# A graph layer's rotations: light groups two to a turn, the last heavy group applied between them

### What does this kernel compute?

```python
def _build_mat(rots, idx_i, idx_j, ndim):
    def step(mat, t):
        i, j, theta = t
        c = jnp.cos(theta)
        s = jnp.sin(theta)
        ri = mat[i]
        rj = mat[j]
        mat = mat.at[i].set(c * ri - s * rj)
        mat = mat.at[j].set(s * ri + c * rj)
        return (mat, None)
    mat0 = jnp.eye(ndim, dtype=rots.dtype)
    mat, _ = jax.lax.scan(step, mat0, (idx_i, idx_j, rots))
    return mat.T
...
    x = x + _L0_gnn_ref(_layernorm(x, axis=-1), edge_weight, src, dst)
    x = x + _L0_ffn_ref(_layernorm(x, axis=-1)[None], ...)[0]
```

### What does the change do?

Two light groups make a turn of the loop, and `hot`, `decay`, `share` and `light` have two buffers each. Targets are marked at the head of a group for the group after it; decoding, folding and the search for indices run one group further ahead, with a second index buffer (`later_*`) whose gather alternates with the first. The share scan reads its start from the other buffer, and the carry of `kept` is copied by ScalarE. One block of the last heavy group is applied in the first light group and one in each of the groups 3, 4 and 5 (counted from 0). The number of light groups is five plus two to a turn: with seven, the loop runs once.

```diff
-    LIGHT_ENDS = 4
+    LIGHT_SINGLE = 5
...
-        hot = v["carve"](4 * GB * D, P, GB, D)
...
+        hot = [v["carve"]((4 + k) * ROOM, P, GB, D) for k in range(2)]
+        decay = [v["carve"]((6 + k) * ROOM, P, K2, GB * P) for k in range(2)]
+        share = [v["carve"]((8 + k) * ROOM, P, K2, GB * P) for k in range(2)]
...
+        def applied(q, ahead):
+            if isinstance(q, int):
+                return [0]
+            return [GB - ahead] if 0 < ahead < GB else []
+
+        def light_groups(engine, m, turn, chain_of=None, links=0):
+            turn(0, 0, 4)
+            with engine.Fori(0, m) as pair:
...
+                turn(pair, 1, 4)
+                turn(pair + 1, 0, 4)
...
+            turn(m, 1, 3)
+            turn(m + 1, 0, 2)
+            turn(m + 1, 1, 1)
+            turn(m + 2, 0, 0)
```

On GpSimd:

```diff
+            def light_turn(q, k, ahead):
+                if ahead > 2:
+                    gather_terms(q * 2 + n + (k + 3))
+                if ahead > 3:
+                    if k == 0:
+                        gather_d(q + n + 3)
+                    else:
+                        gather_later(q + 1)
+
             gather_terms(n + 2)
-            gather_d(n + 3)
...
+            gather_later(0)
+            light_groups(pool, m, light_turn)
```

On VectorE:

```diff
+            def light_turn(q, k, ahead):
+                j = q * 2 + k
+                if ahead > 0:
+                    mark_targets(1 - k)
...
+                    dve.wait_ge(carried, j)
+                keep_rows(j, k, 1).then_inc(kept_ready, 1)
+                keep_rows(j, k, 0)
...
+                dve.wait_ge(before_done, j + 1)
+                dve.tensor_tensor(scaled[:, :], light[k][:, 1, :], before_ps, ALU.mult).then_inc(scaled_ready, 1)
+                if ahead > 1:
+                    c.mark(decode_begin(j + n + 2))
...
+                if ahead > 2:
+                    if k == 0:
+                        dve.wait_ge(later_gathered, q * (16 * GB) + 16 * GB)
+                        c.mark(dve.tensor_tensor(term_f[:, :], later_index_f[:, :], later_d[:, :], ALU.add))
+                    else:
+                        dve.wait_ge(d_gathered, (q + n) * (16 * GB) + 3 * (16 * GB))
+                        c.mark(dve.tensor_tensor(term_f[:, :], index_f[:, :], gathered_d[:, :], ALU.add))
...
+                share_rows(j, k, 1)
+                share_rows(j, k, 0)
```

On VectorE, ahead of the light groups:

```diff
+            fold_end(0)
+            mark_targets(0)
+            link(decode_begin(n + 1))
...
+            link(find_term(n + 2))
+            find_term_end()
```

On ScalarE:

```diff
+            def light_turn(q, k, ahead):
+                j = q * 2 + k
+                if ahead > 0:
+                    decay_diagonals(j + 1, 1 - k)
+                    copy_decay(j + 1, 1 - k, 1)
                 share_diagonals(j)
                 if ahead > 0:
...
+                    copy_decay(j + 1, 1 - k, 0)
+                for block_of in applied(q, ahead):
+                    for slot in range(3 * block_of, 3 * block_of + 3):
+                        copy_applied(n, slot, at_once=True)
```

On TensorE:

```diff
+            def light_turn(q, k, ahead):
+                j = q * 2 + k
+                if ahead > 0:
+                    decay_products(j + 1, 1 - k, 1)
                 kept_so_far(j)
...
                 if ahead > 0:
...
+                    decay_products(j + 1, 1 - k, 0)
+                for block_of in applied(q, ahead):
+                    apply(n, 3 * block_of, at_once=True)
+                share_products(j, k)
+                for block_of in applied(q, ahead):
+                    apply(n, 3 * block_of + 1, at_once=True)
+                    apply(n, 3 * block_of + 2, at_once=True)
...
             pe.wait_ge(t_copied, n * UP + 1)
-            for slot in range(2 * UP):
-                apply(n, slot, at_once=True)
```

More of the change, by code:

```diff
@@ L618, in rotations_phase @@
         m_sb = sb("m_sb", [P, K2, D])
-        hot = v["carve"](4 * GB * D, P, GB, D)
[L622 to L629, removed]
+        ROOM = GB * D
+        assert K2 * GB * P == ROOM and 11 * ROOM + K2 * (GB * P + 1) <= v["HELD"] and K2 * D <= ROOM
+        hot = [v["carve"]((4 + k) * ROOM, P, GB, D) for k in range(2)]
+        decay = [v["carve"]((6 + k) * ROOM, P, K2, GB * P) for k in range(2)]
+        share = [v["carve"]((8 + k) * ROOM, P, K2, GB * P) for k in range(2)]
+        decay_diag = v["carve"](10 * ROOM, P, GB, P)
+        share_diag = v["carve"](10 * ROOM + GB * P, P, GB, P)
+        kept = v["carve"](11 * ROOM, P, K2, GB * P + 1)
+        turned_m = v["carve"](0, P, K2, D)
+        later_index_f = sb("later_index_f", [P, GB])
+        later_index_i = sb("later_index_i", [P, GB], I32)
+        later_d = sb("later_d", [P, GB], I32)
+        light = [sb(f"light{k}", [P, 2, GB]) for k in range(2)]
         spill = sb("spill", [P, GB])
         scaled = sb("scaled", [P, GB])
-        share_before = sb("share_before", [P, K2])
         nothing = sb("nothing", [P, 1])
@@ L671, in groups, with light_pairs @@
             return engine.value_load(groups_i[0:1, 0:1], min_val=1, max_val=MAX_GROUPS)
-        def light_turns(engine):
+        def light_pairs(engine):
             return engine.value_load(groups_i[0:1, 1:2], min_val=1, max_val=MAX_GROUPS)
+        def applied(q, ahead):
[5 more added lines that the diff above has]
+            with engine.Fori(0, m) as pair:
+                if chain_of is not None:
+                    assert chain_of.n == links, chain_of.n
+                    chain_of.loop(pair, 2 * links)
+                turn(pair, 1, 4)
+                turn(pair + 1, 0, 4)
+                if chain_of is not None:
+                    assert chain_of.n == chain_of.per, chain_of.n
+            if chain_of is not None:
+                chain_of.close(m)
+            turn(m, 1, 3)
+            turn(m + 1, 0, 2)
+            turn(m + 1, 1, 1)
+            turn(m + 2, 0, 0)
         def level_columns(a, level, side):
@@ L775, in _, with gather_later @@
                 gather_d(i + 3)
-            m = light_turns(pool)
-            gather_terms(n + 2)
-            gather_d(n + 3)
[L780 to L784, removed]
+            m = light_pairs(pool)
+            def gather_later(j):
+                pool.wait_ge(later_ready, j + 1)
+                pool.sem_inc(gathers_begun, 1)
+                for b in range(GB):
+                    pool.indirect_dma_start(
+                        out=later_d[:, b:b + 1], out_offset=None, in_=d_table[:, :],
+                        in_offset=bass.IndirectOffsetOnAxis(ap=later_index_i[:, b:b + 1], axis=0)
+                    ).then_inc(later_gathered, 16)
+            def light_turn(q, k, ahead):
[6 more added lines that the diff above has]
+                        gather_later(q + 1)
+            gather_terms(n + 2)
+            gather_later(0)
+            light_groups(pool, m, light_turn)
+            pool.wait_ge(raw_gathered, (m * 2 + n) * (16 * GB) + 5 * 16 * GB)
             pool.wait_ge(d_gathered, (m + n) * (16 * GB) + 3 * 16 * GB)
+            pool.wait_ge(later_gathered, m * (16 * GB) + 16 * GB)
         @block.vector
@@ L895, in vectors_rows, with fold_begin @@
                                                 vt_other[:, b, :], ALU.mult, ALU.add)
[L897 to L903, removed]
+            def fold_begin():
+                return dve.scalar_tensor_tensor(spill[:, :], fresh[:, TARGET, :], float(LAST), fresh[:, AT_OTHER, :],
+                                                ALU.is_equal, ALU.mult)
@@ L904, in fold_light, with fold_end, mark_targets @@
+            def fold_end(k):
+                dve.tensor_tensor(light[k][:, 0, :], fresh[:, AT_TARGET, :], spill[:, :], ALU.add)
+                dve.tensor_tensor(light[k][:, 1, :], fresh[:, AT_OTHER, :], spill[:, :],
                                   ALU.subtract).then_inc(light_ready, 1)
-            def mark_targets():
+            def mark_targets(k):
                 for b in range(GB):
-                    last = dve.tensor_scalar(hot[:, b, :], iota_row[:, :], fresh[:, TARGET, b:b + 1], None,
+                    last = dve.tensor_scalar(hot[k][:, b, :], iota_row[:, :], fresh[:, TARGET, b:b + 1], None,
@@ L917, in keep_rows, with share_rows @@
                                               ALU.mult, ALU.add)
-            def share_rows(j, h):
+            def share_rows(j, k, h):
                 dve.wait_ge(share_done, j * K2 + (K2 - h))
[L922 to L931, removed]
-                if ahead > 2:
[L933 to L941, removed]
+                dve.tensor_tensor_scan(share[k][:, h, :], decay[k][:, h, :], share_ps[h],
+                                       share[1 - k][:, h, GB * P - 1:GB * P], ALU.mult, ALU.add).then_inc(shared, 1)
@@ new lines, in light_turn @@
+            def light_turn(q, k, ahead):
+                j = q * 2 + k
+                if ahead > 0:
+                    mark_targets(1 - k)
+                if not (isinstance(j, int) and j == 0):
+                    dve.wait_ge(carried, j)
```

(146 more changed lines are left out.)

24 lines of the change are left out of this document (11 added, 13 removed).

### Where does the old version spend its time?

One profiled execution on the slowest core, in us unless ns is written; L12 is line 12 of the kernel. 1 busy time (PEld: TensorE's weight loads), 2 busy tenths in 40 slices (PEclk: granted clock), 3 DMA queues, 4 the chain that ended last, 5 costly groups with the idle time before them and its releaser, 6 DMA issues. The chain is left out here.

```text
span 653.7 us, 9219 instructions
## 1 busy us (share of the span) xinstructions
PE 501.8 (77%) x2079; PEld 346.9 (53%) x2079; DVE 432.4 (66%) x1135; ACT 257.3 (39%) x828; POOL 257.0 (39%) x277
## 2 busy tenths in 40 slices
PE   0724501489676666658999999999999997899997
PEld 0403400357546565534665665655655654688886
DVE  7999984786606777557878778778778855222222
ACT  0302500256612323304555545545545544433332
POOL 2000006586405566013454454465455451694000
PEclk9865955599955667758999999999999999899999
DMA  9954210000000000000000000000000000022222
GB/s 260 251 88 155 54 52 1 1 3 1 1 1 1 1 1 3 0 0 2 0 2 0 0 0 0 0 0 0 0 0 0 0 0 2 24 74 74 74 75 71
DMA packets 12280, 20.74 MB, mean 32 GB/s; under 512 B 3981, under 2 KB 10871, under 8 KB 12011
## 3 DMA queue, kind: packets, MB, share of 16 engines
q1 hardware_dynamic: 9428, 20.42, 11.5%
q0 software_dynamic: 2304, 0.10, 0.5%
q10 hardware_dynamic: 528, 0.00, 0.0%
HBM read 9.87 MB, written 10.65 MB: 31 GB/s over the span
## 5 line engine op out<-in xcount | busy, mean ns | idle before, releaser
L1645 PE MATMUL logit_ps<-wxs,normed_t 128*125 128x512 f32 x200 | 90.2, 593 | 3.0 <-ACT normed_t L1604 3.0
L1661 PE MATMUL zt_ps<-weights,normed 125*128 125x512 f32 x200 | 90.0, 593 | 0.0
L1878 PE MATMUL sum_ps<-q_sb,here 128*125 128x256 f32 x400 | 88.1, 384 | 2.0 <-ACT here L1858 2.0
L1878 PEld LDWEIGHTS sum_ps<-q_sb,here 128*125 128x125 f32 x400 | 76.0, 190 | 14.1 <-ACT here L1858 2.4
L1460 POOL TENSOR_TENSOR logits<-logits,top 125x512 f32<-125x512 f32 x50 | 52.1, 1043 | 42.3 <-DVE top L1532 42.3
L1456 POOL TENSOR_TENSOR deviation<-deviation,minus_half 125x4 f32 (+1 forms) x26 | 26.2, 1009 | 107.7 <-DVE deviation L1515 107.7
L1892 DVE TENSOR_TENSOR done<-sum_ps,x_sb 125x256 f32<-125x256 f32 x50 | 21.2, 425 | 70.3 <-DMA out_x<-done 52.4
L1645 PEld LDWEIGHTS logit_ps<-wxs,normed_t 128*125 128x125 f32 x200 | 37.3, 187 | 50.9 <-issue 49.9
L1661 PEld LDWEIGHTS zt_ps<-weights,normed 125*128 125x128 f32 x200 | 36.1, 190 | 35.8 <-issue 35.8
L1587 ACT ACTIVATE logits<-logits 125x512 f32<-125x512 f32 x50 | 31.5, 630 | 56.5 <-POOL logits L1460 56.4
L1623 PE MATMUL rotated_ps<-mat_t,x_t 128*125 128x256 f32 x200 | 51.0, 401 | 3.5 <-DVE deviation L1515 3.5
(11 more groups left out here) (280 smaller groups left out, 904.9 us busy)
## 6 DMA issues: line engine op xcount, KB each, us to landing
out_x<-done SPq DMA_DIRECT2D x50, 125.0 KB
x_sb<-in_x SPq DMA_DIRECT2D x1, 5600.0 KB
term_table<-wt_sb SPq DMA_DIRECT2D x1, 2975.0 KB
d_table<-wt_sb SPq DMA_DIRECT2D x1, 743.8 KB
x_sb<-in_x SPq DMA_DIRECT2D x1, 650.0 KB
gathered_d<-d_table,index_i POOLq DMA_INDIRECT x36, 2.5
raw<-term_table,term_i POOLq DMA_INDIRECT x36, 2.3
wt_sb<-in_L_ffn_W_x SPq DMA_DIRECT2D x1, 512.0 KB
```

Of the source, the lines that this page charges most:

```text
L1645: last = pe.matmul(logit_ps[j][:, :], normed2_t[:, j, k * TP:(k + 1) * TP], wxs[:, k, :], start=(k == 0), stop=(k == K2 - 1))
L1661: last = pe.matmul(zt_ps[k][:, :], normed2[:, m % SLOTS, j, k * P:(k + 1) * P], weights[:, j, :], start=False, stop=True, skip_group_check ...
L1878: last = pe.matmul(sum_ps[j][:, :], here[:, j, k, :], q_sb[:, k, :], start=(k == 0), stop=(k == PAIRS - 1))
```

### How fast was the old version?

| | before |
|---|---|
| median of 3 runs | 652.81 us (649.57 to 655.64) |
| profiled execution | 655.53 us |
| its span | 653.7 us |
| PE busy | 501.8 us (77%) |
| DVE busy | 432.4 us (66%) |
| ACT busy | 257.3 us (39%) |
| POOL busy | 257.0 us (39%) |

### Faster or slower?

Change in run time: -2.9%.

The changed kernel takes 632.11 us (median of 4 runs, 631.33 to 633.90) where the kernel before took 651.19 us (the three runs above and one more, 648.08 to 655.64). The ratio is 0.971, with a 95% interval of 0.964 to 0.977: about 3% faster, 19 us.

The account below looks back on a forecast made before the run. The prediction took order and waits, not one engine's work, to bound the kernel where the change acts; -25 + 10.7 + 6 - 4.5 = -13 us gave 640 us, with a range of 633 to 648 us.

Parts of the forecast that it names:

- applying three blocks inside the last turns costs TensorE some 2 us each, 6 us: In the last light turns: three heavy-group blocks applied there add some 2 us of TensorE each, +6 us, an estimate.
- The early index, -25 us: Ahead of the light groups: the first term index falls at 175 instead of 200.4 us, 25 us earlier.
- Four rounds of 13.6 us: In the light groups: each index still waits for the previous turn's gathers; four rounds follow, last index at about 229 us.
- Three whole groups behind the last index instead of two, +10.7: Behind the last term index: three whole light groups stand where it was two, giving back 10.7 us.
- -4.5 us for targets and decoding ahead: In three light turns: marking targets and decoding ahead of the products saves about 1.5 us each, 4.5 us, an estimate.
- The other side, 665 us: In the light groups: blocks hold TensorE's queue, seven turns take 13.6 us, four of them 5 us more; kernel 665 us.

### Why was the prediction right in direction and too small?

The prediction was 640 us with a range of 633 to 648 us; 632.1 us lies just under it. Faster was right; of a gain of 19 us it forecast 13.

**The main cause of the measured gain**, as the runs show it, is that the four blocks of the last heavy group no longer stand ahead of the first light group, whose scaled row (the step behind `kept_so_far`) comes at 181.2 instead of 198.9 us (-17.7 us), and that the light groups carry the blocks without giving this back: from that row to the end of the scans the changed kernel takes 76.7 us, where the old groups took 81.6 us without blocks (-4.9 us). Two things make the groups so. In the old kernel with the blocks spread and its single buffers kept, the stretch was 87.2 us and the kernel 643.4 us; with the paired groups and two buffers, but the first term index left late, 81.7 us (in the shortest run, 636.3 us) and 640.5 us; with the early index as well, 76.7 and 632.1 us. The other way round, with all of the change but the blocks put back ahead of the groups, the kernel took 642.8 us. As ratios, the spread alone (0.987) and the rest without it (0.985) multiply to about the whole (0.971), so each brings about half of the gain. The paired groups with neither the spread nor the early index were not run.

**The step that failed** is the term "applying three blocks inside the last turns costs TensorE some 2 us each, 6 us". It measured zero: the changed kernel with all blocks left out took 633.8 us, no less than 632.1 us with them, and its last scan ended at 258.39 us against 257.94 us. Up to the fifth index the blocks sit in time in which VectorE waits for a gather: the indices stand at the same times, within 0.2 us, with the blocks and without. In the last three groups, which carry two of them, TensorE's granted clock was 0.77 (of 2.4 GHz) with the blocks and 0.66 without, and the other products there took 19.0 instead of 23.1 us, which pays for most of the blocks' own 5.9 us. The prediction took the blocks' duration at one clock and left all other durations as they were. The Trainium skill ("TensorE: Matmul & The Clock Gate", "Part 1: The HAM clock gate") has the array at half clock by default and at the full clock while it has lately been busy. This case's trace agrees: in the changed kernel the second eight share products of a group took 1.06 us in each group with a block's read ahead of them and 1.91 to 1.92 us in each group without a block.

**The early index, -25 us.** The prediction counted the first term index, moved ahead of the light groups, as 25 us of gain. It came 27.5 us earlier, 1.5 us of it because the heavy groups had ended earlier in that execution. But it was counted as a gain of its own, and that it is not: the same early index in the old groups (blocks spread, single buffers) gave 642.6 us where 643.4 us stood without it, since the second index still waited behind the next group's scaled row, at 195.8 us. Of the kernels run it paid only in the groups that are shorter than a round of gathers. The new ones are: without the gathers from `d_table` the stretch from the first scaled row to the end of the scans shrank from 76.7 to 67.1 us and the kernel to 625.8 us. In the new groups a first index put 7.2 us later cost 8.4 us of the median, and 3.7 us at the last scan of the one execution that was traced, the shortest.

**Four rounds of 13.6 us,** from one term index to the next, with every index waiting for the gathers. That the rounds stay and bind was right for the changed kernel: its four later indices each wait 2.0 to 3.3 us for the gathers' DMA. In the kernel before, such a wait shows only ahead of the last of the four (1.25 us); ahead of the others the decoding behind the scaled row ran without one, so the two chains kept about the same pace there. The four rounds took 52.1 us in all instead of 54.2, 13.0 us each (-2.1 us), which was not foreseen. GpSimd's issues were busy 32.4 instead of 34.4 us in them, and in both kernels each round was the busy time of its eight issues and 4.7 to 5.1 us more; so the shorter issues would account for the difference, but no run isolates them.

**Three whole groups behind the last index instead of two, +10.7, and -4.5 us for targets and decoding ahead.** Together +6.2 us were forecast; in the run without the blocks the stretch from the last index to the end of the scans was 33.4 us where the kernel before had 26.0 us, +7.4 us, so these two terms together were about right. With the blocks' 6 us on top the forecast for the stretch was +12.2 us and the measured growth 6.9 us. This 5 us, the 2 us of the rounds and the 2.5 us of the start make the difference at the last scan; the rest of the span was 1.0 us longer in the changed execution, and the medians differ by 19.1 us where these two executions differ by 21.6 us.

**The other side, 665 us,** asked for blocks that hold up TensorE's queue for 5 us in each of four groups. The run without blocks shows that they held up nothing that counts.

### What carries over to other kernels?

When two chains run side by side, here the scans with their products and the gathers with their indices, moving one of them earlier pays only as far as the other is shorter: take each one's period from the trace, or leave one out in a run, before counting the shift as a gain. Work that is moved into another stage's waits is not priced by its own duration: where TensorE runs below its full clock, extra products can shorten those behind them, so look at the granted clock of the stretch that they move into. And to see whether two parts of a change help each other or simply add up, run each without the other and multiply the ratios: the spread of the blocks and the rest of this change came to 0.972, beside 0.971 for the whole, while the early index paid only together with the shorter groups.

### What did the runs show of the hardware that was not expected?

GpSimd's indirect gathers took longer to issue while VectorE ran a scan with both inputs in SBUF (`kept` from `decay` and `nothing`). In the trace of before, timeline:

```profile
222.07 1.28 DVE L915 TENSOR_TENSOR_SCAN wt_sb<-wt_sb,nothing 128x512 f32<-128x512 f32 x1 [1.11 <-ACT wt_sb L1171]
...
222.42 1.68 POOL L711 DMA_INDIRECT gathered_d<-d_table,index_i  x1 [0.30 <-issue]
```

In the changed kernel, one issue inside such scans and one during a scan whose second input is in PSUM (`y_ps`):

```profile
190.64 2.45 DVE L967 TENSOR_TENSOR_SCAN wt_sb<-wt_sb,nothing 128x512 f32<-128x512 f32 x2
...
191.38 1.29 POOL L773 DMA_INDIRECT raw<-term_table,term_i  x1 [0.30 <-issue]
...
199.91 1.27 DVE L974 TENSOR_TENSOR_SCAN wt_sb<-wt_sb,y_ps 128x512 f32<-128x512 f32 x1
...
200.45 0.94 POOL L773 DMA_INDIRECT raw<-term_table,term_i  x1 [2.76 <-DVE term_i L873]
```

The slowed issues have one pattern, in the light groups of every trace of this case: each began while a `kept` scan was running and ended 0.74 to 0.77 us after the end of that scan, so that it took 1.02 to 1.94 us. The issue of 222.42 us ended 0.75 us after the scan's end at 223.35 us. That of 191.38 us ended 0.76 us after the end of the first of its two scans, at 191.91 us, and before the end of the second. Issues that began before such a scan and reached into it, or began with it (within 0.01 us) or in its last 0.13 us, took 0.94 to 0.95 us, and so did every issue that began during a scan with its second input in PSUM. In most rounds of before two of the eight issues met `kept` scans and were slowed (1.68 and 1.33 us), in most of the changed kernel's one (1.29 us): that is about what each round became shorter. The Trainium skill ("SBUF — State Buffer", "SBUF: two separate sides") says that VectorE and GpSimd share a pair of SBUF ports under an exclusive lock: of a VectorE instruction with two SBUF inputs and a GpSimd instruction that reads SBUF, the one that starts first has the pair for its whole length and the other waits. The pattern here fits that. That the port is the reason was not tested by a run.
